# A four-layer graph network on one core: first layer of the edge MLP on two row halves, padded 64-row products, window bases loaded eight at a time, two sum tables, a one-hot made by ScalarE

### What does this kernel compute?

```python
# layer 1: degree-normed sum over the edges
h = x * src_norm[:, None]
agg = jax.ops.segment_sum(h[src], dst, num_segments=n)
x = layernorm(x + (agg * dst_norm[:, None]) @ W + b)

# layer 2: attention over the edges, S = 9, H = 8 heads of 16
def mlp2(e, w1, b1, w2, b2):
    return jax.nn.relu(e @ w1 + b1) @ w2 + b2
q = (x @ Wq).reshape(n, H, 16)
wk, wv = mlp2(edge_feat, k_w1, ...), mlp2(edge_feat, v_w1, ...)
# k[e,o] = wk[e,o] * sum_{d,s} x[src][e,d] * sh[e,s] * Cqk[d,s,o];  v likewise with Cv and wv
attn = jnp.einsum('ehd,ehd->eh', q[dst], k)
alpha = segment_softmax(attn, dst)
upd = jax.ops.segment_sum(v * alpha[..., None], dst, num_segments=n)
x = layernorm(x + batchnorm(x @ W_self + upd @ W_out))
```

### What does the change do?

1. The first MLP layer multiplies two halves of a group's edges at once: `feat` holds edges 0 to 255 on partitions 0 to 63 and edges 256 to 511 on partitions 64 to 127, `L2_w1` stands on both halves, and the products go to `b_hid_vt` and to `b_v`. ScalarE's `hidden` empties two banks and stands ahead of the third `high`.
2. The last low matrix of each split product has zero rows 64 to 127, so its matmul takes 128 rows where it took 64.
3. Window bases are read eight at a time.
4. Layer 1's window adds alternate between two tables, each add waiting for the one two before; `layer1` adds the tables together span by span.
5. In the attention loop the target one-hot is made by ScalarE, as relu(1 - |i - d|), in four `Abs` and one `Relu`, and both one-hots have two buffers. VectorE's `make_pick` takes the place of `make_onehot` ahead of the scans.

```diff
 # setup
-        loads.append((sb["L2_w1"][:, 0:D], dram["L2_k_w1"]))
-        loads.append((sb["L2_w1"][:, D:2 * D], dram["L2_v_w1"]))
+        for rows in (slice(0, D), slice(D, P)):
+            loads.append((sb["L2_w1"][rows, 0:D], dram["L2_k_w1"]))
+            loads.append((sb["L2_w1"][rows, D:2 * D], dram["L2_v_w1"]))
...
+                dve.memset(sb[name + "_lo"][D:P, KC - 1, :].bitcast(F32), 0.0)
...
+LOADED = 8
 def window_starts(nc, sb, group):
+    last = min(group + LOADED, NG)
     return nc.values_load_multi_w_load_instructions(
-        sb["win_base"][0:1, group:group + 1], engines=[mybir.EngineType.DVE], ...)[1][0]
+        sb["win_base"][0:1, group:last], engines=[mybir.EngineType.DVE], ...)[1]
...
+def add_group(nc, dve, sums, group, bases, added, tables):
     i = group % CGR
+    turns = len(tables)
+    if group >= turns:
+        dve.wait_ge(added, group - turns + 1)
+    window = tables[group % turns][:, :, bass.ds(bases[group % LOADED], W)]
+    return dve.tensor_tensor(window, window, sums[:, :, i * W:(i + 1) * W], ALU.add)
...
 # weighted_sum (count_and_sum passes one table)
+            dve.memset(sb["acc_odd"][:], 0.0).then_inc(cleared, 1)
...
+                if g % LOADED == 0:
+                    bases = window_starts(nc, sb, g)
+                add_group(nc, dve, sums[j % 2], g, bases, added, [sb["acc"], sb["acc_odd"]]).then_inc(added, 1)
...
 # layer1, vector; TensorE waits for merged, k + 1
+            for k, (a, b) in enumerate(SPANS):
+                cols = slice(a * P, b * P)
+                dve.tensor_tensor(sb["acc"][:, :, cols], sb["acc"][:, :, cols], sb["acc_odd"][:, :, cols], ALU.add
+                                  ).then_inc(merged, 1)
...
 # attention_loop, scalar
+            def make_onehot(g, p):
+                if not (is_first(g, 0) or is_first(g, 1)):
+                    act.wait_ge(sum_ps, g - 1)
+                for t in range(TG):
+                    nc.scalar.activation(onehot[p][:, t, :], sb["iota_row"][:], ACT.Abs, scale=-1.0,
+                                         bias=sb["dst_local"][:, bass.ds(TG * g + t, 1)]).then_inc(apart, 1)
+                act.wait_ge(apart, TG * (g + 1))
+                nc.scalar.activation(onehot[p][:], onehot[p][:], ACT.Relu, scale=-1.0, bias=sb["ones"][:, 0:1]
+                                     ).then_inc(onehot_ready, 1)
...
-                nc.scalar.activation(hid[p][:], b_hid_vt[:], ACT.Relu, bias=sb["L2_b1"][:, 0:1]).then_inc(hid_sb, 1)
+                for half, bank in enumerate((b_hid_vt, b_v)):
+                    nc.scalar.activation(hid[p][:, half * (GE // 2):(half + 1) * (GE // 2)], bank[:, 0:GE // 2], ACT.Relu,
+                                         bias=sb["L2_b1"][:, 0:1]).then_inc(hid_sb, 1)
...
                 if next:
+                    hidden(g + 1, q)
                     high(g + 1, q, 2)
-                    hidden(g + 1, q)
...
+                if front:
+                    make_onehot(g, p)
                 if has_two(g):
                     take_rows(*in_two(g, n, p))
...
 # attention_loop, tensor
-                nc.tensor.matmul(b_hid_vt[:], sb["L2_w1"][:], feat[p][:], start=True, stop=True).then_inc(hid_ps, 1)
+                nc.tensor.matmul(b_hid_vt[:, 0:GE // 2], sb["L2_w1"][0:D, :], feat[p][0:D, :], start=True, stop=True)
+                nc.tensor.matmul(b_v[:, 0:GE // 2], sb["L2_w1"][D:P, :], feat[p][D:P, :], start=True,
+                                 stop=True).then_inc(hid_ps, 1)
...
-                return nc.tensor.matmul(bank[:], lo[0:D, KC - 1, :], z_hi[p][0:D, KC - 1, :], start=False, stop=True)
+                return nc.tensor.matmul(bank[:], lo[:, KC - 1, :], z_hi[p][:, KC - 1, :], start=False, stop=True)
...
 # attention_loop, vector
-                if back:
-                    make_onehot(g - 1)
+                if has_two(g):
+                    make_pick(*in_two(g, n, p))
                 if front:
                     maxima(g, n, p)
-                if has_two(g):
-                    make_pick(*in_two(g, n, p))
```

More of the change, by code:

```diff
@@ L211, in _ @@
                 dve.wait_ge(split, k + 1)
-                dve.tensor_tensor(sb[name + "_lo"][:], paths[name][:], sb[name + "_hi"][:].bitcast(F32), ALU.subtract)
+                for part in ((slice(0, P), slice(0, KC - 1)), (slice(0, D), slice(KC - 1, KC))):
+                    dve.tensor_tensor(sb[name + "_lo"][part], paths[name][part], sb[name + "_hi"][part].bitcast(F32),
+                                      ALU.subtract)
+                dve.memset(sb[name + "_lo"][D:P, KC - 1, :].bitcast(F32), 0.0)
             dve.tensor_scalar(line_scaled[:], line_cur[:], DST_SCALE, None, ALU.mult).then_inc(scaled_done, 1)
@@ L435, in split_rows @@
     eng.tensor_tensor(pieces[:, :, 3 * D:4 * D], rest, pieces[:, :, D:2 * D], ALU.subtract).then_inc(last, 1)
+LOADED = 8
 def window_starts(nc, sb, group):
+    last = min(group + LOADED, NG)
     return nc.values_load_multi_w_load_instructions(
[L441 to L448, removed]
+        sb["win_base"][0:1, group:last], engines=[mybir.EngineType.DVE], min_val=0, max_val=(NWIN - 1) * W,
+        skip_runtime_bounds_check_because="each base was clamped to the last window when it was made")[1]
+def add_group(nc, dve, sums, group, bases, added, tables):
     i = group % CGR
[L450 to L453, removed]
+    turns = len(tables)
[3 more added lines that the diff above has]
+    return dve.tensor_tensor(window, window, sums[:, :, i * W:(i + 1) * W], ALU.add)
 def count_and_sum(nc, dram, sb):
@@ L490, in one_hots, with add @@
                 ts.then_inc(hot, 1)
-            def add(g):
+            def add(g, bases):
                 j = g // CGR
@@ L495, in add @@
                     dve.wait_ge(applied, j + 1)
-                add_group(nc, dve, sb, sums[j % 2], g, added).then_inc(added, 1)
-            for g in range(NG):
-                one_hots(g)
+                add_group(nc, dve, sums[j % 2], g, bases, added, [sb["acc"]]).then_inc(added, 1)
+            for g in range(NG + 2 * CGR):
+                if g < NG:
+                    one_hots(g)
                 if g >= 2 * CGR:
-                    add(g - 2 * CGR)
-            for g in range(NG - 2 * CGR, NG):
-                add(g)
+                    if (g - 2 * CGR) % LOADED == 0:
+                        bases = window_starts(nc, sb, g - 2 * CGR)
+                    add(g - 2 * CGR, bases)
             dve.wait_ge(tallied, HB * CHUNKS)
@@ L609, in _ @@
             dve.memset(sb["acc"][:], 0.0).then_inc(cleared, 1)
-            dve.wait_ge(cleared, 1)
+            dve.memset(sb["acc_odd"][:], 0.0).then_inc(cleared, 1)
+            dve.wait_ge(cleared, 2)
             for g in range(NG):
@@ L864, in layer1 @@
         ph = Phase(nc, ctx, "layer1")
-        near_done, biased, scaled, x_sum, turned, evicted, made, q_out, stored = (
-            ph.sem(n) for n in ("near_done", "biased", "scaled", "x_sum", "turned", "evicted", "made", "q_out", "stored"))
+        merged, near_done, biased, scaled, x_sum, turned, evicted, made, q_out, stored = (
+            ph.sem(n) for n in ("merged", "near_done", "biased", "scaled", "x_sum", "turned", "evicted", "made", "q_out", "stored"))
         norm = Norm(nc, ph, sb)
@@ L878, in _ @@
             for k, (a, b) in enumerate(SPANS):
+                pe.wait_ge(merged, k + 1)
                 for i in range(b - a):
@@ L1150, in attention_loop @@
                                 "kw_ready", "u_ready", "vw_ready", "dve_set"))
-        xt_sb, hid_sb, w_sb, ex_sb, vt_sb, sum_sb, high_sb = (
-            ph.sem(n) for n in ("xt_sb", "hid_sb", "w_sb", "ex_sb", "vt_sb", "sum_sb", "high_sb"))
+        xt_sb, hid_sb, w_sb, ex_sb, vt_sb, sum_sb, high_sb, apart = (
+            ph.sem(n) for n in ("xt_sb", "hid_sb", "w_sb", "ex_sb", "vt_sb", "sum_sb", "high_sb", "apart"))
         vx_ready = ph.sem("vx_ready")
@@ L1162, in attention_loop @@
         rows = [ph.sb(f"rows{p}", [P, TG, 2 * D]) for p in two]
-        feat = [ph.sb(f"feat{p}", [D, GE]) for p in two]
+        feat = [ph.sb(f"feat{p}", [P, GE // 2]) for p in two]
         sh = [ph.sb(f"sh{p}", [P, KC, GE]) for p in two]
@@ L1173, in attention_loop @@
         wv = ph.sb("wv", [P, GE])
-        pick = ph.sb("pick", [P, TG, P])
-        onehot = ph.sb("onehot", [P, TG, P])
+        pick = [ph.sb(f"pick{p}", [P, TG, P]) for p in two]
+        onehot = [ph.sb(f"onehot{p}", [P, TG, P]) for p in two]
         u = ph.sb("u", [P, GE])
@@ L1354, in load @@
                     sp.wait_ge(hid_ps, g - 1)
-                sp.dma_start(feat[p][:], dram["edge_feat"][:, edges]).then_inc(feat_in[p], 16)
+                for half in two:
+                    sp.dma_start(feat[p][half * D:(half + 1) * D, :],
+                                 dram["edge_feat"][:, bass.ds(g * GE + half * (GE // 2), GE // 2)]).then_inc(feat_in[p], 16)
                 bases = window_bases(nc, mybir.EngineType.SP, sb, TG * g)
@@ L1390, in prepare @@
```

(33 more changed lines are left out.)

### What does the profiler show before the change?

How to read it: one execution, slowest core, us unless ns; L and a number is a source line. 1 busy time by engine, 2 the same in 40 slices (tenths; PEclk the granted TensorE clock), 3 DMA queues, 4 the chain that set the end, 5 groups by cost and what they waited for, 6 DMA issues and landing times. The chain is left out here.

```text
span 5253.0 us, 90715 instructions
## 1 busy us (share of the span) xinstructions
PE 4557.3 (87%) x21470; PEld 3143.3 (60%) x21470; DVE 4164.5 (79%) x9453; ACT 2211.8 (42%) x4712; POOL 2430.6 (46%) x2660
## 2 busy tenths in 40 slices
PE   2788876769999999999999999999999677777776
PEld 0222342347777777677777777777776566666665
DVE  5999954349999999999999999999996455455554
ACT  1777730025555555555555555555553100000000
POOL 1000000015555555555555555555553377777774
PEclk9999978869999999999999999999998555555555
DMA  2121115347877787778877888778783244444442
GB/s 55 79 92 74 74 49 218 146 108 173 176 174 174 176 177 175 172 174 176 176 174 173 175 177 175 172 174 176 174 176 85 59 101 101 98 102 100 100 103 63
DMA packets 560270, 719.35 MB, mean 137 GB/s; under 512 B 201126, under 2 KB 309478, under 8 KB 556262
## 3 DMA queue, kind: packets, MB, share of 16 engines
q1 hardware_dynamic: 501670, 634.62, 48.5%
q0 software_dynamic: 52288, 81.11, 8.7%
q10 hardware_dynamic: 6208, 2.47, 0.2%
HBM read 663.54 MB, written 54.36 MB: 137 GB/s over the span
## 5 line engine op out<-in xcount | busy, mean ns | idle before, releaser
L1309 POOL DMA_INDIRECT attn_rows<-x_twice,attn_idx x808 | 992.5, 1228 | 237.9 <-issue 178.5
L1659 POOL DMA_INDIRECT msg_rows<-a_rows,msg_idx x808 | 794.3, 983 | 371.0 <-issue 232.7
L1252 ACT CAST attn_z_hi<-attn_z 128x512 fp32r<-128x512 f32 x1010 | 621.6, 620 | 253.7 <-DVE attn_z L1501 247.8
L1501 DVE TENSOR_TENSOR attn_z<-attn_xt,attn_sh 128x512 f32<-128x512 f32 x1010 | 679.3, 689 | 27.4 <-ACT attn_xt L1242 6.3
L1328 POOL TENSOR_TENSOR acc_den<-acc_den,attn_sums 128x256 f32 x808 | 583.7, 722 | 188.7 <-POOL acc_den L1328 151.8
L1697 PE MATMUL msg_at_dst<-msg_bwin,msg_pick 128*128 128x64 f32 x1616 | 397.6, 428 | 287.1 <-DVE msg_pick L1723 226.3
L1697 PEld LDWEIGHTS msg_at_dst<-msg_bwin,msg_pick 128*128 128x128 f32 x1616 | 359.8, 328 | 367.4 <-DVE msg_pick L1723 268.7
L1507 DVE TENSOR_TENSOR attn_z_lo<-attn_z,attn_z_hi 128x512 fp32r<-128x512 f32 x808 | 552.2, 683 | 1.4 <-ACT attn_z_hi L1252 1.0
L1330 POOL MEMSET acc_den<- 128x6656 f32 x1 | 5.6, 5645 | 1056.9 <-POOLq L90 1056.9
L1637 ACT ACTIVATE msg_msg<-msg_pre 128x256 f32<-128x256 f32 x202 | 84.2, 417 | 957.7 <-DVE msg_pre L1738 957.7
L529 PE MATMUL count_bank<-count_key_hot,count_lo_hot 128*128 128x400 bf16 x1395 | 336.3, 352 | 134.8 <-DVE count_key_hot L488 130.2
(11 more groups left out here) (285 smaller groups left out, 10798.9 us busy)
## 6 DMA issues: line engine op xcount, KB each, us to landing
attn_sh<-in_edge_sh SPq DMA_DIRECT2D x404, 640.0 KB
attn_dst<-dst_scaled SPq DMA_DIRECT2D x202, 256.0 KB
attn_qwin<-q_rows SPq DMA_DIRECT2D x808, 64.0 KB
attn_mask<-dst_step SPq DMA_DIRECT2D x202, 256.0 KB, 3.5
msg_dst<-dst_scaled SPq DMA_DIRECT2D x202, 256.0 KB, 3.2
counts<-chunk SPq DMA_DIRECT2D x15, 3100.0 KB, 9.7
chunk_late<-counts SPq DMA_DIRECT2D x15, 3100.0 KB, 10.6
attn_feat<-in_edge_feat SPq DMA_DIRECT2D x202, 128.0 KB
```

Source lines behind the costliest of these rows:

```text
L1252: nc.scalar.copy(z_hi[p][:, c, :], z[:, c % 2, :]).then_inc(high_sb, 1)
L1309: pool.indirect_dma_start(rows[p][:, t, :], None, dram["x_twice"], bass.IndirectOffsetOnAxis(ap=idx[p][:, t:t + 1], axis=0)).then_inc(rows ...
L1501: dve.tensor_tensor(z[:, c % 2, :], xt[p][:], sh[p][:, c, :], ALU.mult).then_inc(z_ready, 1)
L1659: pool.indirect_dma_start(rows[p][:, t, :], None, dram["a_rows"], bass.IndirectOffsetOnAxis(ap=idx[p][:, t:t + 1], axis=0)).then_inc(rows_ ...
```

### How long did it take before?

| What | us |
|---|---|
| median of three runs | 5253.76 |
| the profiled execution, its own time | 5254.67 |
| the profiled execution, span in the trace | 5253.0 |
| TensorE busy (share of the span) | 4557.3 (87%) |
| VectorE busy | 4164.5 (79%) |
| ScalarE busy | 2211.8 (42%) |
| GpSimd busy | 2430.6 (46%) |

### What was predicted before the run?

The attention loop, 202 rounds of 14.1 us with TensorE busy throughout and VectorE nearly so, was taken to set most of the time. 5254 - 80 (attention) - 45 (layer 1) = 5129; predicted 5130 us, between 5065 and 5185.

### Faster or slower?

Run time went up by 4.2%.

The changed kernel is slower: 5479.44 us (median of 8 runs, 5471.15 to 5483.4) beside 5257.57 us for the kernel before in the same session (8 runs, 5251.25 to 5263.21), a ratio of 1.0421, 95% interval 1.041 to 1.0433. The prediction was 5130 us.

What follows compares the result with a forecast made beforehand.

Steps and rivals of the forecast that it cites:

- the chain from the head sums through the target sums, the row copy and the exponential to `u`: Attention round: this dependency path stays; only the wait between exponential and `vx` goes, 0.4 us of 14.1.
- where the prediction had 80: Attention loop: 0.4 us less in each of 202 rounds, about 80 us.
- The chain of waits: Attention round: head sums, target sums, row copy, exponential, `vx`, low parts, `u`, back to head sums; keeps the round from shortening by 0.7 us.
- The rival that the prediction feared most: Attention loop: ScalarE's one-hot takes 4 us, not 2.1; round grows 0.7 us, time about 5350 us; chance of slower 0.05.
- the 0.4 us of the estimate: First MLP layer in the attention loop: two overlapping half-width products relieve TensorE by 0.4 us a round.
- The 0.3 us estimated for padding the 64-row products: Attention loop, TensorE: removing the gaps at the 64-row products saves 0.3 us a round.
- Layer 1's sum: Layer 1's window adds fall under the product's pace: 43 us and half the last chunk's adds, less about 4, some 45 us.
- where nothing was forecast: Count stage: the adds hide behind one-hots, so nothing is gained.

### Why was the prediction wrong?

**The main cause.** The change moved `pick`, the one-hot that VectorE makes from a group's `dst`, ahead of the scans, and with it the wait for the `dst` load. SyncE issues its loads in program order; the mask load waits for the second scan, and the `dst` load stands behind it. So each round's scans waited for a load that could not be issued before the scans of the round before had ended: 4.09 us from the scan's end to the issue, 8.60 us to `pick`, 3.14 us through `pick` and the scans, 15.83 us for a round that had taken 14.24. With `pick` put back behind the scans alone the kernel took 5136 us; with `dst` issued first of a group's loads and `pick` left in its new place, 5078 us; with the mask load issued behind the next group's loads, 5077 us; and the kernel before with nothing but `pick` moved ahead took 5661 us. The change as a whole took 5479 us, the kernel before 5258 us (5250 and 5248 in the sessions of the other runs). In the trace of the changed kernel SyncE spent 78.6 of 140 us in nine waits for the scan, and then issued the mask, feature, sh and `dst` loads one behind the other. The Trainium skill, page "DMA: Bandwidth & Descriptors", section "Anatomy of one DMA — SWDGE (gpsimd) path", says that DMA engines do not wait on semaphores and that any wait happens on the issuing sequencer before dispatch; the trace agrees in that the waits stand at SyncE.

**The step that failed.** The prediction said that the chain from the head sums through the target sums, the row copy and the exponential to `u` stays and that VectorE merely reaches `vx` 0.4 us earlier, for a round shorter by 0.4 us. It followed the compute engines only: that `pick` at its new place could wait for its `dst` load was not reckoned with at all, and this wait, put at nothing, was 2.4 us a round; with the one-hot's 0.8 us gone from VectorE, the round grew by 1.6. The trace before held the warning (two timelines, SyncE's and VectorE's):

```profile
2504.77 0.56 SPq L1364 DMA_DIRECT2D attn_dst<-dst_scaled  x1
...
2512.41 0.75 DVE L1553 TENSOR_TENSOR attn_onehot<-iota_row,dst_local 128x512 f32<-128x512 f32 x1
...
2516.55 0.68 DVE L1488 TENSOR_TENSOR attn_pick<-attn_dst,node_of_part 128x512 f32<-128x512 f32 x1
```

`pick` was to move to the one-hot's place, 7.6 us behind the issue of its load. The load needed longer: in the same trace the last of its 16 arrivals comes 10.5 us after the issue (median of the 40 loads from 2400 to 3200 us with all 16 recorded). Where it stood, `pick` had 1.3 us to spare, and it was moved ahead by 4.1.

**What was right.** With that loop out of the way the round came out as forecast: 13.84 us with `dst` issued first, 79 us less over the 201 rounds than before, where the prediction had 80. The gain came where it was placed: from the end of the exponential to the start of `vx` the kernel before took 0.59 us (mean from 2400 to 3200 us; the prediction read 0.40 in one round), the kernel with `dst` issued first 0.23. The chain of waits was the one named: TensorE's head sums then wait for `u` (0.2 us a round), and `z` in four of ten rounds for the row copy (up to 0.3 us). But the gain needed `pick` ahead of the scans, which the prediction did not say. With `pick` put back behind them that step took 0.51 us and the round 14.14, so taking the one-hot from VectorE gained only 0.10 us a round; that this kernel's 5136 us lie close to the predicted 5130 is luck, since its 201 rounds gained 21 us and the stretches outside the attention loop 100, where 80 and 45 had been forecast.

The rival that the prediction feared most, ScalarE's five one-hot instructions taking 4 us, did not come: in the changed kernel they ran from 2506.33 to 2508.36, 2.0 us, where 2.1 were estimated, with 1.7 us to spare. From the start of the first MLP layer to that of the split product behind it took 0.63 us (2510.00 to 2510.63) where it had taken 1.05 (2501.98 to 2503.03), the 0.4 us of the estimate: the two half-width products start 0.01 us apart, at 2510.00 and 2510.01. The Trainium skill, page "TensorE: Matmul & The Clock Gate", section "Part 3: Packing small matmuls — row/col tiling", has it that matmuls on different row groups run at once; the trace agrees. The 0.3 us estimated for padding the 64-row products was not measured by itself.

**Terms that were mis-sized.** Layer 1's sum gained 66 us, not 45. The estimate took the 43 us that one group of products waited for the adds; the better reading is by chunk, of the 15 in which the counts are read back. Before, a chunk took 14.6 us, the 31 adds at 0.47 us each; after, it takes 10.6 us, the pace of TensorE's 50 products, and 15 chunks at 4 us less are 59 us; the end of the stage, shorter by the last chunk's adds and longer by the merge, gives the other 7. The stretch up to layer 0's first product gained 11 us where nothing was forecast: VectorE's idle time ahead of the count stage's 465 adds fell from 28.6 to 15.8 us. The message loop, which the change does not touch, took 1032 us from its first to its last activation instead of 1050; this was not explained.

### What carries over to other kernels?

Before an instruction is moved earlier, look up when the load that it reads was issued and when it landed, what the issuing queue waited for just ahead of that issue, and what now stands behind the instruction. If the queue's wait is for something behind the moved instruction, the legs add up to a loop; where their sum is longer than the round was, it is the new round, however idle the engines are. A queue that issues in program order passes every wait on to all loads behind it, so the load that is needed first should be issued first, and the wait that is met last should stand last. When the busy shares of the busiest engines fall together at the same clock (here TensorE's and VectorE's from 9 to 8 tenths), look for such a loop through the loads before blaming the engine that got more work.

### What did the runs show that was not expected?

A load of 256 KB lands 3.4 to 3.5 us after its issue as the mask load, the first that SyncE issues after its wait, and 3.9 us as the `dst` load issued right behind it, but 8.1 to 10.5 us as the `dst` load behind 1.28 MB of sh.

And `pick` itself took 685 ns behind the scans but 871 and 873 ns ahead of them in the two runs in which it did not wait; the one-hot that had stood there before took 797 ns. The traces tie this to GpSimd's window adds. From 1300 to 3700 us the 169 `pick`s of the kernel before overlap no such add and take 682 to 687 ns; with `dst` issued first all 174 overlap one for 450 ns or more and take 749 to 947. In the changed kernel, which has both, the 119 that overlap none take 694 ns in the mean and the 14 that overlap one for 150 ns or more 736 to 1067. The two products that make `u` overlap adds for 0.2 and 0.6 us a round in these runs, but each reads one input from PSUM; they stay at 692 ns. No run moved GpSimd's adds, so that they are the reason is not shown.
